# Keys of the first node made tile by tile, and the last attention unit turned and copied in two halves

### What is the reference?

```python
x = x + tanh(g_xattn[1]) * xattn1(layernorm(x), ctx)      # 8 heads, 512 keys
inputs = layernorm(x)                                     # node -1
for c in range(6):
    nsrc = min(c + 1, 5); snode = c - nsrc
    q = ew[c, 0] * (nodes[c - 1] @ We[eq] + be[eq])
    k = ew[c, 1] * (nodes[snode] @ We[ek] + be[ek])
    v = ew[c, 2] * (nodes[snode + nsrc // 2] @ We[ev] + be[ev])
    nodes[c] = act_w[c] * mha(q, k, v) + q                # 8 heads, 256 keys
x = x + tanh(g_ffn[1]) * layernorm_gb(nodes[5])
```

### Which lines change?

- The turn of unit 6 of step 1 now comes ahead of the first value products of that step; these are cut in two, before and after the turn of unit 7.
- The keys of heads 4 to 7 of the first node go to bank 1 for tile 0 and bank 2 for tile 1, so the second tile's product does not wait for the first one's reads. The turned x3 of tile 1 goes to bank 2.
- VectorE makes the low parts of tile 0 before the query stack of step 2, some of them before the normalisation of tile 1; those of tile 1 follow the stack. Its copy of x3 rows comes after the normalisation.
- GpSimd makes the pads of heads 4 to 7 in 16 pieces of 128 columns by tile instead of 8 of 256; the eight of tile 0 come before the query pairs of step 2.
- Filler products (keep_busy) go from 5, 3 and 4 to 3, 2 and 2.
- The last unit of the last step is turned as two halves in two banks; VectorE copies the first half, ScalarE the second. The value products of the first heads come after the first half turn.

```diff
--- before.py
+++ after.py
@@ -364,7 +364,7 @@
             "pv_full ctx_done c_y_full x3_var x3_rstd x3n_ready x3T_psum node_full node_done "
             "fw_psum fw_done b_rows_full b_rows_act b_rows_dve fb_full f_b_done f_b_lo fo_psum f_r_done k0_full k1_full k0_hi k0_lo k1_hi k1_lo k1_pads "
             "nk_full nk_hi_done nk_lo_done nk_pads_a nk_pads_b nv_full nv_done "
-            "last_var last_rstd last_out"
+            "last_half_turned last_half_copied last_var last_rstd last_out"
         ).split()
         Z = {n: sem(n) for n in names}
         in_up = {n: sem(f"in_up{n}") for n in (2, 3)}
@@ -652,15 +652,25 @@
             for t in range(TT):
                 rstd_step(Z["x3_var"], Z["x3_rstd"], t)
             pool.wait_ge(Z["x3_rstd"], TT)
+            k1_pad = [0]
+
+            def first_pads(t, part, heads):
+
+                cols = slice(128 * t, 128 * t + 128)
+                pool.wait_ge(Z["k1_lo" if part else "k1_hi"], t + 1)
+                for n in heads:
+                    rows = slice(32 * (n % 4), 32 * (n % 4) + 32)
+                    g.tensor_scalar(kpad[lo_rows(n) if part else rows, 0, 0, n, cols], k_first[rows, part, cols].bitcast(F32), 1.0, 0.0,
+                                    ALU.mult, ALU.add).then_inc(Z["k1_pads"], 1)
+                    k1_pad[0] += 1
+                    pool.wait_ge(Z["k1_pads"], k1_pad[0])
+
+            for part in range(2):
+                first_pads(0, part, range(4, 8))
             pair_queries(TT)
-            for part, done in ((0, "k1_hi"), (1, "k1_lo")):
-                pool.wait_ge(Z[done], TT)
-                for n in range(H1 // 2, H1):
-                    rows = slice(32 * (n % 4), 32 * (n % 4) + 32)
-                    g.tensor_scalar(kpad[lo_rows(n) if part else rows, 0, 0, n, :], k_first[rows, part, :].bitcast(F32), 1.0, 0.0,
-                                    ALU.mult, ALU.add).then_inc(Z["k1_pads"], 1)
-                    if part or n == H1 - 1:
-                        pool.wait_ge(Z["k1_pads"], H1 // 2 * part + n - H1 // 2 + 1)
+            for pair in (4, 6):
+                for part in range(2):
+                    first_pads(1, part, (pair, pair + 1))
             every = range(H1)
             key_pads(1, 0, every)
             pair_queries(TT + 1)
@@ -1089,6 +1099,8 @@
                 else:
                     pe.wait_ge(Z["qs_done"], 2 * i + 1)
 
+                if (i, u) == (TT, 1):
+                    pe.wait_ge(Z["k1_lo"], 1)
                 free = before(i) + u - (3 if r == 0 else 2) + 1
                 if free > 0:
                     pe.wait_ge(Z["r_exp_done"], exps(free - 1))
@@ -1097,7 +1109,7 @@
                     if r == 1 and h < H1 // 2:
                         pe.wait_ge(Z["k0_hi" if part == "a" else "k0_lo"], FIRST_KEYS.index((TT - 1, h)) + 1)
                     elif r == 1:
-                        pe.wait_ge(Z["k1_pads"], (0 if part == "a" else H1 // 2) + h - H1 // 2 + 1)
+                        pe.wait_ge(Z["k1_pads"], 12 if h == 5 else 16)
                     else:
                         pe.wait_ge(Z[f"nk_pads_{part}" if r else f"kc_pads_{part}"], H1 * max(r - 2, 0) + h + 1)
                 heads = slice(4 * g + at[0], 4 * g + at[-1] + 1)
@@ -1143,7 +1155,7 @@
                     mm(ps[:, 6 + t, 0:128], x, edge, start=True, stop=False, skip_group_check=True)
                     mm(ps[:, 6 + t, 0:128], f_rw[:], ident, start=False, stop=False, skip_group_check=True)
 
-            def r_values(i, half):
+            def r_values(i, half, keys=None):
 
                 r, t = divmod(i, TT)
                 kt = KTS[r]
@@ -1154,7 +1166,7 @@
                         node_edges(i)
                 for u in (UNITS[r] // 2 * (half + 1) - 2, UNITS[r] // 2 * (half + 1) - 1):
                     pe.wait_ge(*copied(i, u))
-                for k in range(kt):
+                for k in keys or range(kt):
                     for j in range(4):
                         p0 = 128 * ((4 * half + j) * kt + k)
                         last = mm(ps[32 * j:32 * j + 32, 6 + t, 256:384], vals[:, k, 2 * j + half, :], r_probs[:, t, p0:p0 + 128],
@@ -1190,10 +1202,8 @@
                 pe.wait_ge(Z["node_done"], t + 1)
                 for g in range(2):
                     if g and t:
-                        pe.wait_ge(Z["k1_lo"], t)
-                    elif g:
                         pe.wait_ge(*copied(TT - 1, UNITS[0] - 2))
-                    mm(ps[:, 2 if g else 4 + t, 128 * t:128 * t + 128], f_k[:, 0, 128 * g:128 * g + 128], nodes[:, 0, 128 * t:128 * t + 128],
+                    mm(ps[:, 1 + t if g else 4 + t, 128 * t:128 * t + 128], f_k[:, 0, 128 * g:128 * g + 128], nodes[:, 0, 128 * t:128 * t + 128],
                        start=True, stop=True).then_inc(Z["k1_full" if g else "k0_full"], 1)
 
             def second_keys(t):
@@ -1238,7 +1248,9 @@
 
             def x3_T(t):
                 pe.wait_ge(Z["x3n_ready"], t + 1)
-                pe.transpose(ps[:, 6 + t, 128:256], xn[:, t, :], ident).then_inc(Z["x3T_psum"], 1)
+                if t:
+                    pe.wait_ge(*copied(TT - 1, UNITS[0] - 2))
+                pe.transpose(ps[:, 2, 0:128] if t else ps[:, 6, 128:256], xn[:, t, :], ident).then_inc(Z["x3T_psum"], 1)
 
 
             keep_busy(3, 2)
@@ -1256,15 +1268,18 @@
                 turn(i, u)
                 if s + LEAD < len(units):
                     r_scores(*units[s + LEAD])
-                if u == 5:
-                    if i == 1:
-                        residual(1)
-                    r_values(i, 0)
+                if (i, u) == (0, 5):
+                    r_values(0, 0)
+                if (i, u) == (1, 5):
+                    residual(1)
+                if (i, u) == (1, 6):
+                    r_values(1, 0, range(2))
                 if (i, u) == (1, 2):
                     inverses(0)
                     r_values(0, 1)
                 if (i, u) == (1, 4):
                     output(0)
+            r_values(1, 0, range(2, KT))
             inverses(1)
             x3_T(0)
             r_values(1, 1)
@@ -1272,12 +1287,12 @@
             output(1)
             second_keys(0)
             queries(2)
-            keep_busy(0, 5)
+            keep_busy(0, 3)
             x3_T(1)
-            keep_busy(0, 3)
+            keep_busy(0, 2)
             first_keys(1)
             second_keys(1)
-            keep_busy(0, 4)
+            keep_busy(0, 2)
 
 
             for i in range(TT, STEPS):
@@ -1334,11 +1349,22 @@
                     if i + 1 < STEPS:
                         queries(i + 1)
                     turn(i, 1, 1)
+            def last_turn(half):
+
+                at = before(STEPS) - 1
+                pe.wait_ge(Z["r_exp_done"], exps(at, half))
+                pe.wait_ge(*copied(STEPS - 1, 3 - half, -2 * (1 - half)))
+                for n in range(2 * half, 2 * half + 2):
+                    last = pe.transpose(ps[:, 3 - half, 128 * n:128 * n + 128], pq[:, at % 4, 128 * n:128 * n + 128], ident)
+                last.then_inc(Z["r_turned" if half else "last_half_turned"], 1)
+
             node_edges(STEPS - 1)
             turn(STEPS - 1, 2)
+            last_turn(0)
             r_values(STEPS - 1, 0)
-            turn(STEPS - 1, 3)
+            last_turn(1)
             inverses(STEPS - 1)
+            pe.wait_ge(Z["last_half_copied"], 1)
             r_values(STEPS - 1, 1)
             output(STEPS - 1)
 
@@ -1532,7 +1558,7 @@
                 o = nodes[:, r, 128 * t:128 * t + 128]
                 if r == 0:
                     act.wait_ge(Z["x3T_psum"], t + 1)
-                    a.copy(o, ps[:, 6 + t, 128:256]).then_inc(Z["node_done"], 1)
+                    a.copy(o, ps[:, 2, 0:128] if t else ps[:, 6, 128:256]).then_inc(Z["node_done"], 1)
                 else:
                     act.wait_ge(Z["node_full"], i - TT + 1)
                     act.wait_ge(Z["f_r_done"], 1)
@@ -1567,7 +1593,7 @@
                 for n in range(H1 // 2):
                     if n == 2:
                         act.wait_ge(Z["k1_full"], t + 1)
-                        a.activation(k_first[:, 0, 128 * t:128 * t + 128], ps[:, 2, 128 * t:128 * t + 128], ACT.Identity,
+                        a.activation(k_first[:, 0, 128 * t:128 * t + 128], ps[:, 1 + t, 128 * t:128 * t + 128], ACT.Identity,
                                      bias=f_b[:, 2, 0, 1:2]).then_inc(Z["k1_hi"], 1)
                     rows = slice(32 * n, 32 * n + 32)
                     a.activation(kpad[rows, 0, 0, n, 128 * t:128 * t + 128], ps[rows, 4 + t, 128 * t:128 * t + 128], ACT.Identity,
@@ -1601,7 +1627,8 @@
                         q_lo_rows(i + 1)
                     copy_odd(i, 1)
                     r_exp(i, 3)
-            copy_odd(STEPS - 1, 3)
+            act.wait_ge(Z["r_turned"], before(STEPS))
+            a.copy(r_probs[:, TT - 1, 512 * 3 + 256:512 * 4], ps[:, 2, 256:512]).then_inc(Z["copied_odd"], 1)
 
         @block.vector
         def _(dve):
@@ -2014,8 +2041,6 @@
```

(36 more changed lines are left out.)

### What did one profiled run look like?

How to read it: one execution, slowest core, us unless ns; L and a number is a source line. 1 busy time by engine, 2 the same in 40 slices (tenths; PEclk the granted TensorE clock), 3 DMA queues, 4 the chain that set the end, 5 groups by cost and what they waited for, 6 DMA issues and landing times.

```text
span 248.1 us, 5978 instructions; the slowest of 8 cores (244.7 to 248.1 us)
## 1 busy us (share of the span) xinstructions
PE 233.8 (94%) x1973; PEld 186.3 (75%) x1973; DVE 202.6 (82%) x510; ACT 172.5 (70%) x491; POOL 123.3 (50%) x241
## 2 busy tenths in 40 slices
PE   8979999999999999999999898899999999999992
PEld 8745667676777777999997677787877778776771
DVE  5399879978786747997768896789898989989893
ACT  2354976787573516778956875758898989898870
POOL 5059994454020475999013100486258484848410
PEclk9999999999999999999999999979999999999998
DMA  5999303073039630000000000000000000000000
GB/s 113 236 252 240 112 1 108 0 269 115 0 116 303 189 126 1 0 3 0 3 1 0 3 3 1 3 0 0 3 4 3 3 0 3 0 3 1 4 3 21
DMA packets 4157, 13.92 MB, mean 56 GB/s; under 512 B 640, under 2 KB 1568, under 8 KB 3744
## 3 DMA queue, kind: packets, MB, share of 16 engines
q1 hardware_dynamic: 4128, 13.54, 19.0%
HBM read 13.41 MB, written 0.13 MB: 55 GB/s over the span
## 4 chain that ended last, share of the span: by engine, by line
PE 56%; DVE 17%; POOL 8%; issue 8%; ACT 5%; DMA 3%; SPq 1%; POOLq 0%; DVEq 0%; ACTq 0%
PE ps L1127 6%; PE ps L988 6%; POOL kpad L631 6%; PE ps L857 4%; PE ps L840 4%; PE ps L968 4%; PE ps L1160 4%; PE ps L829 4%; PE ps L1109 3%; DMA w_kvc<-in_kc 3%; DVE r_nm L1959 3%; POOL kpad L642 2%; PE ps L1106 2%; DVE nm L1745 2%; ACT pq L1522 2%
## 5 line engine op out<-in xcount | busy, mean ns | idle before, releaser
L1522 ACT ACTIVATE pq<-ps,r_nm 128x256 f32<-128x256 f32 (+1 forms) x112 | 55.7, 507 | 5.8 <-DVE r_nm L1959 5.5
L1959 DVE TENSOR_REDUCE r_nm<-ps 128x2 f32<-128x512 f32 (+1 forms) x64 | 43.3, 681 | 3.0 <-PE ps L1106 2.1
L1127 PE MATMUL ps<-cst,pq 128*128 128x128 f32 x256 | 41.4, 280 | 1.5 <-ACT pq L1522 1.3
L1127 PEld LDWEIGHTS ps<-cst,pq 128*128 128x128 f32 x256 | 29.9, 143 | 9.7 <-ACT pq L1522 5.6
L1401 ACT ACTIVATE pq<-ps,nm 128x508 f32<-128x508 f32 x32 | 22.0, 688 | 20.2 <-DVE nm L1745 19.8
L642 POOL TENSOR_SCALAR kpad<-parts 64x128 fp32r<-64x128 f32 x56 | 16.6, 296 | 28.9 <-DVE parts L1951 25.1
L1527 ACT COPY w<-ps 128x512 f32<-128x512 f32 x32 | 18.8, 588 | 8.5 <-PE ps L1127 8.0
L1522 ACT ACTIVATION_READ_ACCUMULATOR pq<-ps,r_nm 128x1 f32 x112 | 23.0, 205 | 0.0
L1965 DVE COPY w<-ps 128x512 f32<-128x512 f32 x32 | 21.8, 683 | 1.2 <-PE ps L1127 1.1
L1109 PE MATMUL ps<-kpad,parts 128*128 128x512 f32 x64 | 21.5, 437 | 0.8 <-DVE kpad L2080 0.5
L1745 DVE TENSOR_REDUCE nm<-ps 128x1 f32<-128x508 f32 x32 | 21.6, 675 | 0.0
(11 more groups left out here) (278 smaller groups left out, 581.8 us busy)
## 6 DMA issues: line engine op xcount, KB each, us to landing
raw<-in_raw SPq DMA_DIRECT2D x6, 640.0 KB, 4.3
w<-in_w2T SPq DMA_DIRECT2D x2, 1024.0 KB, 6.6
w<-in_w1T SPq DMA_DIRECT2D x1, 2048.0 KB, 11.6
probs<-in_up SPq DMA_DIRECT2D x2, 512.0 KB, 10.8
w_qo<-in_w_qo SPq DMA_DIRECT2D x1, 512.0 KB, 14.0
w_kvc<-in_kc SPq DMA_DIRECT2D x1, 384.0 KB, 7.2
w_kvc<-in_w_kv SPq DMA_DIRECT2D x1, 384.0 KB, 10.5
w<-in_w_ipa SPq DMA_DIRECT2D x1, 384.0 KB, 15.4
```

Source lines behind the costliest of these rows:

```text
L1127: last = pe.transpose(ps[:, 2 + u % 2, 128 * n:128 * n + 128], pq[:, at % 4, 128 * n:128 * n + 128], ident)
L1522: a.activation(pq[:, place % 4, nk * n:nk * n + nk], ps[:, score_bank(i, u), nk * n:nk * n + nk], ACT.Exp, bias=r_nm[:, t, h:h + 1], accum ...
L1959: v.tensor_reduce(r_nm[:, t, 4 * g + at[0]:4 * g + at[-1] + 1], ps[:, score_bank(i, u), :].rearrange("p (n k) -> p n k", n=len(at)), AX.X, ...
```

### How long did it take before?

| | |
|---|---|
| time, median of 3 (lowest, highest) | 247.83 us (247.76, 248.37) |
| profiled execution, time | 249.99 us |
| profiled execution, span of the slowest core (core 1) | 248.1 us |
| spans of the other cores | 244.7 to 245.4 us |
| mean granted TensorE clock, core 1; other cores | 0.989; 0.993 to 0.999 |
| busy, share of the span: PE, DVE, ACT, POOL | 94%, 82%, 70%, 50% |

### What happened to the run time?

Change in run time: +0.27%.

| | before | changed |
|---|---|---|
| time, median | 247.82 us | 248.87 us |
| ratio to before, 95% interval | | 1.0027 [1.0015, 1.0038] |
| profiled execution, span of the slowest core | 248.1 us | 246.9 us |
| mean granted clock of that core | 0.989 | 0.984 |

The kernel became slightly slower. (The two medians differ by 1.05 us, or 0.42%; the ratio on record is smaller, and its interval ends at 0.38%.) The two spans in the table can't be set against each other: the profiled execution of the kernel before took 249.99 us, over 2 us more than its median. Over all executions whose cores are on record, the slowest core's span had a median of 246.2 us (26 executions) and 246.3 us (11) for the kernel before, and of 246.8 us (20) for the changed one.

A forecast was written before the change was run, and what follows sets the result against it. Around 158 us no engine was taken as full: a chain of waits through VectorE, with TensorE waiting, set the time. 1.3 us there plus 0.2 at the end made 1.5, from 247.8 to 246.3 us, range 245.1 to 247.5.

The forecast's parts named there:

- the transition gets 1.3 us shorter: Around 158 us, before the nodes: last low parts done at 160.45 against 161.74, so first row maximum 1.3 us earlier.
- The earlier turns of the last cross-attention units: Ahead of the value products, where these turns took 1.08 us: turning earlier should bring everything about 0.3 us forward.
- the halved last unit brings 0.2 us: At the end: copy of 0.59 falls to about 0.35, but value products wait behind the first half turn; counted 0.2 us.
- the change takes eight filler products away and leaves similar waits: TensorE at the transition: half clock, 0.50 from 164 to 167 on the slowest core, expected to stay; without it, near 245.2.
- the strongest way to the other side: Fewer fillers: half clock earlier, another 3 us at double price; last half turn delays values; near 248.8 us; slower 0.05.

### Why was the prediction wrong?

The forecast was 246.3 us, faster, from 1.3 us at the transition and 0.2 us at the end, with TensorE's clock as before. The kernel took 248.87 us against 247.82 us, a ratio of 1.0027 [1.0015, 1.0038].

**The main cause** of the outcome: the change cut the filler products from 5, 3 and 4 to 3, 2 and 2, and with its new order TensorE's granted clock then fell to 0.50 (1.2 of 2.4 GHz) for 6.8 us from about 160 us on. That happened on 31 of 160 core executions (each core of each of 20 executions counted once), and at least one of the eight cores had it in 17 of 20 executions. Such a core ended at 246.6 us (median) where a core with its clock whole at the transition ended at 244.0 us, and the slowest core is the time. With only the last two fillers put back, and the rest of the change kept, the kernel took 246.99 us, a ratio of 0.9946 [0.9923, 0.9970], and none of 56 core executions had the long stretch. With all fillers back it took 246.83 us, a ratio of 0.9951, and none of 64 had it.

**That the transition gets 1.3 us shorter: right.** From the last row maximum of the cross-attention to the first of the nodes it took 10.89 us instead of 12.27 us, 1.37 us less, on every core. The mechanism was the forecast one: no wait for the shared bank (1.09 us before), and the low parts moved into VectorE's idle time and ahead of the query stack. The earlier turns of the last cross-attention units brought VectorE's context product forward by 0.24 us, for the forecast 0.3. The nodes behind kept the shift where the clock was whole: 76.5 us from the first to the last row maximum, as before (76.6).

**That the halved last unit brings 0.2 us: wrong in sign.** With this part alone put into the kernel before, the stretch from the last row maximum to the context product grew from 3.93 to 3.98 us. The copy was 0.22 us shorter, as forecast. But the first value products had filled TensorE's wait for the last exponentials, and now started 0.7 us later, behind the first half turn; the second half turn queued behind them and ended 0.26 us later. The prediction saw this delay and took too little for it.

**That the change takes eight filler products away and leaves similar waits, so that the half clock stays as it is: the step that failed.** (The diff takes five away, 12 to 7, so the eight was a miscount too.) The half clock did not stay at 3.4 us on now and then one core. A stretch of 3.4 us costs its core 1.1 us and one of 6.8 us costs 2.7 us, which is more than the 1.37 us that the transition had won. The fillers looked like mere cost or nothing, since TensorE waited behind them; they were indeed free in time (10.89 us with and without them), but they held the clock. The prediction named this as the strongest way to the other side, with 248.8 us, and gave slower 0.05 (and 0.18 to a time within 0.3%, where the ratio of 1.0027 lies). Its 248.8 us is near the measured 248.87 us, and its description, a half clock that comes earlier and lasts 3 us longer, is what the traces show; the wrong step was to hold it for unlikely. The half clock that the profile before showed on one core, just behind these waits, was a sign that the chance was larger.

**What each part does alone.** The kernel before with the fewer fillers took 248.60 us, 1.0024 [1.0009, 1.0040], with more stretches of 3.4 us (15 of 80 core executions against 17 of 296) and at most one of 6.8 us. The long ones need the new order as well. In the new order the number of fillers right ahead of the nodes' first scores matters most: with none there, 9 of 32 core executions had the long stretch and the kernel took 249.16 us; with two, 31 of 160; with four, none of 56. Three more in the two earlier groups, and two in the last, left at most 9 of 72 and took 248.37 us.

**When the clock falls goes with how long it stays down.** Behind the first two score products of the nodes TensorE runs twelve products of one column each. In the profiled executions of all the kernels, all 5 long stretches began 0.2 to 0.8 us after the start of these products, and all 10 short ones about 1.0 us or more after it. The fall in the changed kernel came early enough to catch them; with four fillers in the last group no profiled core fell that early. That this is why the stretch doubles is not shown, since no run moved these products.

**Cores that fell and cores that did not.** Cores 3 and 7 of the changed kernel kept 1.00 while cores 2, 5 and 6 ran the same gaps at 0.50 from 160 us on, and with two fillers fewer in the last group more cores fell. The Trainium skill, "TensorE: Matmul & The Clock Gate", section "What's actually happening", says that a hardware monitor sets the gate by how busy TensorE has been recently; the runs agree, with 0 of 56 core executions in the long stretch for four products and 31 of 160 for two. The same page of the Trainium skill says in the same section that the same kernel meets the clock's switch at another place from run to run. The record agrees: core 5 had the long stretch in the first execution on record (mean clock 0.984) and not in the second (0.996).

**What stays open.** Which part of the new order turns the short stretch into the long one was not isolated. It may be the closer packing before 156 us that moves the gaps, or the pads; no run separates these. The runs also come from more than one chip: those with four fillers in the last group were taken on one, those with none there and with more in the earlier groups on another, and for the changed kernel it is not on record. On both chips the kernel before had no long stretch (0 of 208 and 0 of 88 core executions) and short ones about equally often (11 and 6), and the ratios of these runs are to runs of the kernel before on the same chip. So the chip is an unlikely cause, but no run excludes it.

### What carries over to other kernels?

Filler products in a wait can be free in time and still carry weight: before any is cut, look at the granted clock of that stretch on every core, and if one of them is at 0.50 there already, expect that it can come more often and last longer. On eight cores a fall that hits one core in five sets nearly every time, since the slowest core counts; a gain read from the median core has to be set against it. And before work is split to shorten a copy, see what stands in the engine's queue between the halves: here a filled wait was emptied to save 0.22 us, and 0.26 us was lost.

### What did the runs show of the hardware that was not expected?

- In 15 falls at the transition the half clock came in two lengths only, 3.4 us (10 times) and 6.8 us (5 times), costing 1.1 and 2.7 us of the core's time. The long ones all began in the first 0.8 us of the twelve one-column products, the short ones later.
- Two 128x128 products (about 0.45 us of TensorE in an idle gap of 0.59 us) decided whether the long one occurs: 31 of 160 core executions without them, 0 of 56 with them.
- The same program with the same gaps kept 1.00 on some cores and fell to 0.50 on others in one execution.
